# Skip diagonals of a scan layer made by GpSimd and added by TensorE

**Profiler page.** The page is one execution under the profiler, slowest core; times in us unless marked ns, Lnnn a source line. Parts: engine busy times, 40 slices in busy tenths (PEclk is TensorE's granted clock), DMA queues, the critical chain, the costliest instruction groups (busy, mean ns, idle before and its releaser), DMA issues.

```text
span 287.6 us, 5301 instructions; the slowest of 8 cores (284.4 to 287.6 us)
## 1 busy us (share of the span) xinstructions
PE 267.6 (93%) x2117; PEld 170.3 (59%) x2117; DVE 106.6 (37%) x320; ACT 80.7 (28%) x215; POOL 29.2 (10%) x99
## 2 busy tenths in 40 slices
PE   0489999999999999999999999999999899899795
PEld 0477455556555555555556655565656599798461
DVE  0703111232242214123312443142154347858743
ACT  1112221112112211121121112122312248757351
POOL 6200000000000000000000001440000410000020
PEclk9998888888888888888888888999999999999998
DMA  6999999999999999999999999999999600000003
GB/s 153 322 317 344 311 344 346 336 345 340 341 333 330 341 337 349 337 342 342 334 346 343 341 332 327 348 337 343 332 323 268 187 1 2 0 2 1 0 2 146
DMA packets 12856, 75.66 MB, mean 263 GB/s; under 512 B 1696, under 2 KB 2080, under 8 KB 4896
## 3 DMA queue, kind: packets, MB, share of 16 engines
q1 hardware_dynamic: 12832, 75.32, 78.3%
HBM read 74.27 MB, written 1.05 MB: 262 GB/s over the span
## 4 chain that ended last, share of the span: by engine, by line
PE 87%; DVE 6%; DMA 2%; ACT 2%; issue 1%; POOL 0%; SPq 0%; DVEq 0%; ACTq 0%
PE CT_PS L994 47%; PE S_PS L1016 7%; PE CTX_PS L1047 4%; PE PT_PS L1029 4%; PE C_PS L1021 3%; DMA X<-x 2%; PE S_PS L1200 2%; PE CTX_PS L1055 2%; PE CT_PS L1098 1%; PE GEN_PS L1200 1%; DVE K L649 1%; PE GEN_PS L1069 1%; PE S_PS L1105 1%; PE GEN_PS L1062 1%; PE S_PS L1062 1%
## 5 line engine op out<-in xcount | busy, mean ns | idle before, releaser
L994 PE MATMUL CT_PS<-K,WKV 128*64 128x256 f32 x1024 | 142.1, 427 | 0.4 <-ACT CLT L857 0.4
L994 PEld LDWEIGHTS CT_PS<-K,WKV 128*64 128x64 f32 x1024 | 75.0, 151 | 45.6 <-issue 8.7
L474 DVE TENSOR_REDUCE NEGMAX<-S_PS 128x1 f32<-128x257 f32 x32 | 13.5, 421 | 97.1 <-PE S_PS L1016 97.1
L820 ACT ACTIVATE PR<-S_PS,NEGMAX 128x257 f32<-128x257 f32 x32 | 15.2, 476 | 96.4 <-DVE NEGMAX L474 96.4
L813 ACT COPY CT<-CT_PS 128x256 f32<-128x256 f32 x32 | 11.9, 373 | 60.2 <-PE CT_PS L994 60.2
L399 POOL COPY PL<-PR 128x1 f32<-128x1 f32 x32 | 5.9, 184 | 185.1 <-DVE PR L484 185.1
L1016 PE MATMUL S_PS<-CT,QB 128*128 128x257 f32 x64 | 24.4, 466 | 0.1
L1016 PEld LDWEIGHTS S_PS<-CT,QB 128*128 128x128 f32 x64 | 10.7, 210 | 11.2 <-issue 10.9
L1047 PE MATMUL CTX_PS<-PT,C 128*64 128x64 f32 x256 | 15.5, 247 | 0.0
L491 DVE TENSOR_TENSOR PD<-PT_PS,CONSTS 32x512 f32<-32x512 f32 x8 | 5.4, 679 | 26.3 <-PE PT_PS L1036 26.3
L1029 PE MATMUL PT_PS<-CONSTS,PR 128*128 128x128 f32 x64 | 15.1, 322 | 0.0
(11 more groups left out here) (250 smaller groups left out, 279.6 us busy)
## 6 DMA issues: line engine op xcount, KB each, us to landing
K<-ctx SPq DMA_DIRECT2D x62, 1024.0 KB, 21.6
K<-ctx SPq DMA_DIRECT2D x4, 512.0 KB, 19.1
X<-x SPq DMA_DIRECT2D x2, 512.0 KB, 6.4
out<-XN SPq DMA_DIRECT2D x4, 256.0 KB, 2.4
WA<-wa SPq DMA_DIRECT2D x1, 784.0 KB, 24.6
TAPB<-taps SPq DMA_DIRECT2D x1, 616.0 KB, 17.9
WQ<-wq SPq DMA_DIRECT2D x1, 512.0 KB, 8.3
WQK<-wqk SPq DMA_DIRECT2D x1, 512.0 KB, 9.1
```

What stands on the lines that cost most here:

```text
L474: V.reduce_max(NEGMAX[:, i % 2:i % 2 + 1], S_PS[i % 2][:, 0:NKV], AX.X, negate=True).then_inc(max_made, 1)
L820: A.activation(PR[:, i % 2, :], S_PS[i % 2][:, 0:NKV], ACT.Exp, bias=NEGMAX[:, one], scale=1.0, accum_out=SUMS[:, one]).then_inc(exp_made, 1)
L994: last = mm(CT_PS[i % 2][c * LKV:(c + 1) * LKV, 0:KMAIN], WKV[:, e, :], K[:, i % SLOTS, e, c, :], start=e == 0, stop=e == EC - 1)
```

**Timings so far.**

| | before |
|---|---|
| median of the timed runs | 287.64 us |
| the profiled execution's own time | 289.44 us |
| its span on the slowest core, core 5 | 287.6 us |
| spans of the cores | 284.4 to 287.6 us |
| busy in the span: PE, DVE, ACT, POOL | 93%, 37%, 28%, 10% |
| results of the first layer begin on PE | 250.48 us |
| results of the second layer begin on PE | 267.87 us |

**Reference program.**

```python
def _hydra(u, in_w, conv_w, conv_b, dt_bias, A_log, D, fcD_w, norm_w, out_w):
    ...
    xBC = silu(_causal_conv(xBC, conv_w, conv_b))
    xs, Bm, Cm = xBC[..., :DIN], xBC[..., DIN:DIN + DST], xBC[..., DIN + DST:]
    ...
    y_fw = _ssm_scan(x4, dt_fw, A, Bm, Cm)          # h = exp(dt A) h + dt x B;  y = h C
    y_bw = flip(_ssm_scan(flip(x4), dt_bw, A, flip(Bm), flip(Cm)))
    y = y_fw moved one step later + y_bw moved one step earlier
    y = y + xs * repeat(xs @ fcD_w.T + D, HD)       # the skip
    yz = y * silu(z)
    y = yz * rsqrt(mean(yz ** 2) + 1e-5) * norm_w
    return y @ out_w.T
```

**Patch.** GpSimd takes the second group's decays, both additions of the bias row and the skip diagonals DG from VectorE. The skip is no longer added to GH by VectorE: TensorE multiplies XT by DG into the same banks in which it then accumulates XT by W. VectorE makes the skip factors of both groups ahead of the second group's scaled products. On TensorE the products of B and C stand ahead of the gates.

```diff
--- before.py
+++ after.py
@@ -230,7 +230,7 @@
         low_filled, low_made = sem("low_filled"), sem("low_made")
         ht_filled = sem("ht_filled")
         wsum_step, wmean_filled, wn_made = sem("wsum_step"), sem("wmean_filled"), sem("wn_made")
-        base_step = sem("base_step")
+        base_step, bias_added = sem("base_step"), sem("bias_added")
 
         early_exp, gate_step, owt_made, tapw_made, turn_made = (sem(n) for n in (
             "early_exp", "gate_step", "owt_made", "tapw_made", "turn_made"))
@@ -416,6 +416,33 @@
             rstd(1, 1)
             shifts(1)
 
+            def decays(y, g):
+
+                pool.wait_ge(ad_made, y + 1)
+                pool.tensor_tensor(DEC[:, g, :, :, :], *decays_and_reach(g), ALU.mult).then_inc(dec_made[g], 1)
+
+            def with_bias(t):
+
+                if t == 0:
+                    pool.wait_ge(last_w_loaded, 16 * 3)
+                pool.wait_ge(base_step, t + 1)
+                pool.tensor_tensor(X[:, t, :], X[:, t, :], BUP[:, :], ALU.add).then_inc(bias_added, 1)
+
+            def skip_diagonals(y, g):
+
+                pool.wait_ge(gd_made[g], y + 1)
+                pool.tensor_tensor(DG[:, g, :, :], GD[:, g, :].unsqueeze(2).broadcast_to([P, NH, L]),
+                                   OWN.unsqueeze(1).broadcast_to([P, NH, L]), ALU.mult).then_inc(dg_made[g], 1)
+
+            for y in range(LAYERS):
+                decays(y, 1)
+                if y == 0:
+                    with_bias(0)
+                for g in range(GROUPS):
+                    skip_diagonals(y, g)
+                if y == 0:
+                    with_bias(1)
+
             for t in range(TILES):
                 pool.wait_ge(sqx_made, 2 * t + 1)
                 pool.tensor_scalar(VAR[:, t, 2:3], VAR[:, t, t:t + 1], 1.0 / E, EPS, ALU.mult, ALU.add).then_inc(sum_made, 1)
@@ -525,13 +552,6 @@
                     V.tensor_copy(TURN[:, k, k * NH:k * NH + P], IDENT)
                     last = V.tensor_copy(TURN[:, k, P * (1 - k):P * (1 - k) + NH], small("fcd").rearrange("p (k h) -> p k h", h=NH)[:, k, :])
                 last.then_inc(turn_made, 1)
-
-            def with_bias(t):
-
-                if t == 0:
-                    dve.wait_ge(last_w_loaded, 16 * 3)
-                dve.wait_ge(base_step, t + 1)
-                V.tensor_tensor(X[:, t, :], X[:, t, :], BUP[:, :], ALU.add).then_inc(x_added, 1)
 
             def weights():
                 dve.wait_ge(early_exp, 2)
@@ -637,12 +657,6 @@
                 dve.wait_ge(xt_filled[g], y + 1)
                 V.tensor_tensor(GD[:, g, :], XT_PS[g][:, P:P + NH], small("drow"), ALU.add).then_inc(gd_made[g], 1)
 
-            def skip_diagonals(y, g):
-
-                dve.wait_ge(gd_made[g], y + 1)
-                V.tensor_tensor(DG[:, g, :, :], GD[:, g, :].unsqueeze(2).broadcast_to([P, NH, L]),
-                                OWN.unsqueeze(1).broadcast_to([P, NH, L]), ALU.mult).then_inc(dg_made[g], 1)
-
             def scaled_products(y, g):
 
                 dve.wait_ge(gm_made, y + 1)
@@ -652,15 +666,9 @@
                 dve.wait_ge(gh_made[g], y + 1)
                 V.tensor_tensor(GH[:, g, 0, :, :], GH[:, g, 0, :, :], GH[:, g, 1, :, :], ALU.add).then_inc(gs_step[g], 1)
 
-            def with_skip(y, g):
-
-                dve.wait_ge(dg_made[g], y + 1)
-                dve.wait_ge(gs_step[g], 2 * y + 1)
-                V.tensor_tensor(GH[:, g, 0, :, :], GH[:, g, 0, :, :], DG[:, g, :, :], ALU.add).then_inc(gs_step[g], 1)
-
             def kernel_of_steps(y, g):
 
-                dve.wait_ge(gs_step[g], 2 * y + 2)
+                dve.wait_ge(gs_step[g], y + 1)
                 dve.wait_ge(seg_exp[g], y + 1)
                 V.tensor_tensor(W[:, g, :, :], W[:, g, :, :], GH[:, g, 0, :, :], ALU.mult).then_inc(w_made[g], 1)
 
@@ -702,17 +710,14 @@
                         tap(y, step - 2)
                 log_decays(y)
                 tap(y, TAPS - 1)
-                for g in range(GROUPS):
-                    decays(y, g)
-                if y == 0:
-                    with_bias(0)
+                decays(y, 0)
                 reaching_products(y)
-                for g in range(GROUPS):
-                    scaled_products(y, g)
-                    both_ways(y, g)
+                scaled_products(y, 0)
+                both_ways(y, 0)
+                for g in range(GROUPS):
                     skip_factors(y, g)
-                    skip_diagonals(y, g)
-                    with_skip(y, g)
+                scaled_products(y, 1)
+                both_ways(y, 1)
                 for g in range(GROUPS):
                     kernel_of_steps(y, g)
                 for g in range(GROUPS):
@@ -721,8 +726,6 @@
                     linear_part()
                 for g in range(GROUPS):
                     output(y, g)
-                if y == 0:
-                    with_bias(1)
 
 
             def mix(t):
@@ -1261,20 +1264,28 @@
                     last = mm(SEG_PS[g][:, 0:NH * L], SEGM[way], DEC[:, g, way, :, :].rearrange("p h l -> p (h l)"), start=way == 0, stop=way == WAYS - 1)
                 last.then_inc(seg_filled[g], 1)
 
-            def results(y, g):
-                pe.wait_ge(w_made[g], y + 1)
-                pe.wait_ge(xt_made[g], y + 1)
-                if g == 1:
-
-                    pe.wait_ge(xt_made[0], y + 1)
+            def by_head(y, g, kernel, first, last_one):
+
                 for k in range(FT):
                     for b in range(GB):
                         rows = slice(b * L, (b + 1) * L)
                         for half in range(2):
                             h = 2 * k + half
-                            last = mm(Y_PS[g][b][half * HP:(half + 1) * HP, k * L:(k + 1) * L], XT[rows, g, h * HP:(h + 1) * HP], W[rows, g, h, :],
-                                      start=True, stop=True)
-                last.then_inc(y_filled[g], 1)
+                            last = mm(Y_PS[g][b][half * HP:(half + 1) * HP, k * L:(k + 1) * L], XT[rows, g, h * HP:(h + 1) * HP], kernel[rows, g, h, :],
+                                      start=first and k == 0, stop=last_one, skip_group_check=True)
+                return last
+
+            def skips(y, g):
+                pe.wait_ge(dg_made[g], y + 1)
+                pe.wait_ge(xt_made[g], y + 1)
+                if g == 1:
+
+                    pe.wait_ge(xt_made[0], y + 1)
+                by_head(y, g, DG, True, False)
+
+            def results(y, g):
+                pe.wait_ge(w_made[g], y + 1)
+                by_head(y, g, W, False, True).then_inc(y_filled[g], 1)
 
             def out_project(y, g):
 
@@ -1295,13 +1306,13 @@
 
             for y in range(LAYERS):
                 project(y)
+                products(y)
                 gates(y)
-                products(y)
                 by_time(y)
                 for g in range(GROUPS):
                     segments(y, g)
                 if y == LAYERS - 1:
-                    pe.wait_ge(x_added, 3 * TILES)
+                    pe.wait_ge(bias_added, TILES)
                     pe.wait_ge(seg_exp[0], LAYERS)
                     rows_before(0, 0)
                 if y == 0:
@@ -1309,6 +1320,8 @@
                     pe.wait_ge(mid_w_loaded, 32)
                     pe.wait_ge(seg_exp[0], 1)
                     linear_up()
+                for g in range(GROUPS):
+                    skips(y, g)
                 for g in range(GROUPS):
                     results(y, g)
                 for g in range(GROUPS):
```

More of the change, by code:

```diff
@@ L704, in _ @@
                 tap(y, TAPS - 1)
+                decays(y, 0)
+                reaching_products(y)
+                scaled_products(y, 0)
+                both_ways(y, 0)
                 for g in range(GROUPS):
-                    decays(y, g)
-                if y == 0:
-                    with_bias(0)
-                reaching_products(y)
-                for g in range(GROUPS):
-                    scaled_products(y, g)
-                    both_ways(y, g)
                     skip_factors(y, g)
-                    skip_diagonals(y, g)
-                    with_skip(y, g)
+                scaled_products(y, 1)
+                both_ways(y, 1)
                 for g in range(GROUPS):
```

**After the run.** The kernel now needs 0.53% less time.

The changed kernel takes 0.9947 of the time of the kernel before (95% interval 0.9928 to 0.9966): medians 287.24 us (34 runs) against 289.19 us (33 runs beside them). That is 1.5 us (0.0053 of 289.19), between 1.0 and 2.1. The medians lie further apart because the ratio leaves out the executions in which one die ran over 1% longer at a lower clock, or which took over 1.5% more than the fastest, and the medians don't. The prediction's 287.1 us lies beside the measured median, but it was reckoned from 287.64 us, the median of the first two runs of before; as a difference it was 0.5 us, a third of what was measured.

The account below looks back on a forecast made before the run. The prediction took TensorE to set the time around the change: 0.2 us lost in the first layer and 0.7 us gained in the second, net 0.5 us off 287.64, giving 287.1 us, between 286.4 and 288.0 us.

Parts of the forecast that it names:

- The added head products cost 0.70 us per layer: TensorE, directly ahead of the results: one group's added set of head matmuls takes 0.35 us, two take 0.70 us per layer.
- First layer: 0.2 us lost: First layer, TensorE: free at about 249.95, plus 0.70 of added products gives 250.65 to 250.75 against 250.48, 0.2 us lost.
- Second layer: 0.7 us gained: Second layer, TensorE: L1294's issue ends at about 266.45, plus 0.70 gives 267.15 against 267.87, 0.7 us gained.
- W comes 1.7 and 0.7 us earlier, 2.4 in all, so TensorE no longer waits for it: VectorE's W: about 1.7 us earlier by work removed, another 0.7 us because products of B and C no longer follow gates.
- Moving the gates behind the products leaves PE's sum as it is: TensorE's order: placing the gates behind the products of B and C was claimed to leave PE's sum unchanged.
- GpSimd's work fits in its slack: GpSimd's added operations: estimated 0.75 us for 256 elements, about 1.3 us for 512, both fitting before PE needs them.
- The counter-case: Added small matmuls on TensorE cost twice that: 1.0 us more in the first layer, 0.7 in the second, kernel about 288.9.

**Why the prediction was right in direction and short by two thirds.**

**The main cause.** Ahead of the head products TensorE waited for VectorE's W, 0.39 us in the first layer and 1.26 us in the second. The change ends both waits and pays for it with 0.46 us of added head products per layer; this shortens the chain of work on every core by 0.98 us (scan stage 35.07 to 34.09 us; 0.06 in the first layer, the rest in the second). It is also followed by no fall of the clock: in two traces of the kernel before, 5 of 16 cores ran for about 3.4 us at a granted clock of 0.50 soon after the wait of the second layer, which cost such a core 1.3 to 1.6 us; in the changed kernel none of 8 did. Together 1.5 us were measured (ratio 0.9947, interval 0.9928 to 0.9966). That the wait is behind the falls is shown by counts: in the kernels with a wait of 1.26 us or more 8 of 24 cores had one, in those with the wait filled, removed or cut to 0.45 us none of 40. With five products of no use in the wait and nothing else changed, the chain stays at 35.07 to 35.08 us, none of eight cores has the fall, and the kernel takes 0.9948 of before (0.9919 to 0.9977); but part of that ratio is that fewer of its executions had cores with the attention part at a granted clock of 0.81. Of the executions without such a core the medians are 287.86 against 288.81 us, about 1 us less, and of those with one 289.62 (3 executions) against 289.74. The whole change fits this: 286.68 us (20) and 288.78 us (10), against 288.81 (10) and 289.74 (14) of the kernel before, is 2.1 and 1.0 us less, the chain and about 1 us of clock in the one case and the chain alone in the other. These last times of before were taken in another session, so how the 1.5 us split is made likely by this and not shown.

**The added head products cost 0.70 us per layer.** Mis-sized. From the first head product to the first output projection a layer takes 1.17 us before and 1.63 after, so they cost 0.46. The 0.35 us is the distance from the first set to the second in the kernel before, and it holds two things besides work: the start of the stream, and a wait for the second group's W, which ended at 250.76 us, 0.05 us before its set began. In the changed kernel the four sets stand without a pause; the second and the third take 0.23 us each.

**First layer: 0.2 us lost.** It gained 0.06. The added products begin at 12.11 us of the layer, where TensorE was forecast to be free, against 12.63 for the results before; the error is the size of the head products.

**Second layer: 0.7 us gained.** It gained 0.93 to the first output projection. TensorE's stream was named as the bound and is: the head products begin right behind the identity product of X.

**W comes 1.7 and 0.7 us earlier, 2.4 in all, so TensorE no longer waits for it.** The conclusion held, the size did not. The W for which TensorE waits ends 0.8 us earlier in the first layer (11.79 us of the layer in place of 12.58) and 1.9 in the second (10.72). In the first layer VectorE's own operations took longer beside GpSimd's, one scaled product 1.92 us in place of 0.69; with the decays and bias rows back on VectorE, W ended there at 11.12. The order alone brings the gain: with only the order of the products changed, and all of VectorE's work left in place, W comes 0.3 and 0.9 us earlier and the stage is 33.88 us, 0.21 shorter than with the whole change; with everything but the order it is 34.22. The gains don't add up. With the order alone W still sets the time, behind waits of 0.13 and 0.45 us. Moving the skip to TensorE ends these waits and puts 0.46 us of products in their place, so on top of the order it costs 0.26 us in the first layer (13.48 to 13.74 us to the first projection) and brings 0.05 in the second (12.92 to 12.87).

**Moving the gates behind the products leaves PE's sum as it is.** Nearly. With the gates ahead, all else as in the changed kernel, the transposes take 0.24 us longer, 1.14 in place of 0.90, because those of the second group stand behind the masked products; 0.06 us per layer of it came out at the end.

**GpSimd's work fits in its slack.** It did, though the sizes were off: 0.88 us for 256 elements where 0.75 was estimated, 1.04 for 512 where it was 1.3. Moving the decays and bias rows was worth nothing in the stage: put back on VectorE, they leave it at 34.09 us.

**The step that is missing.** The prediction counted only work and waits on core 5, at an unchanged clock. Nothing in it asked what the wait of 1.26 us does to the clock behind it, and core 5 didn't show it; cores 0, 2 and 3 of the same trace did, with stages of 36.4 to 36.7 us against 35.1. The counter-case, that the added products cost twice as much and the kernel takes 288.9 us, was the opposite of what came: they cost less. Its sum was also off: twice the cost is 0.70 us more per layer, which gives 288.5 us and leaves the second layer even.

The Trainium skill (TensorE: Matmul & The Clock Gate, Part 1: The HAM clock gate) says that TensorE's clock is set to 1.2 or 2.4 GHz by how busy the engine has been recently. The traces of the kernel before agree on the cores with a fall: 1.00 ahead of the wait, 0.50 behind it, 1.00 again after about 3.4 us of steady work. On 11 of the 16 cores the same wait brought no fall, and what sets these apart is not shown.

**What to carry to other kernels.**

Where two engines hand work back and forth, first try a change of order on the one whose stream carries the stage: one moved line shortened the stage here by 1.19 us, taking work off VectorE and adding some to TensorE by 0.86, and both together by 0.98, less than the first alone. Price a wait of TensorE by more than its length: look at the granted clock of all cores in the microseconds behind it, since the slowest core sets the time and the one on the page need not be the one that shows the fall. Where such a wait can't be removed, a few products of no use in it may be worth trying: here they gave about 1 us in the executions in which all cores ran the attention part at the full clock, and none in the others. Compare executions of the same clock with each other before a difference of this size is given to a cause.

**What the runs showed of the hardware.**

A single wait of 1.26 us, followed by 0.8 us of 64x64 products and a wait of 0.37 us, was followed by the lower clock on 5 of 16 cores; with waits of 0.45 us or less there it was seen on none of 40. Making the wait 2.17 us did not make the fall more frequent (3 of 8), but once longer: one core lost 2.8 us (38.46 against 35.66). Which core is hit differed from trace to trace, and none was hit whose attention part ran at 0.81.

In the changed kernel some of VectorE's operations with two inputs in SBUF wait for GpSimd's operations on such inputs. DVE and POOL, core 7 of after, first layer:

```profile
240.76 1.39 DVE L634 TENSOR_TENSOR K<-AD,CONSTS 128x512 f32<-128x512 f32 x1
...
242.99 1.92 DVE L663 TENSOR_TENSOR K<-DT,K 128x512 f32<-128x512 f32 x1
244.94 0.43 DVE L667 TENSOR_TENSOR K<-K 128x256 f32<-128x256 f32 x1
```
```profile
240.55 1.04 POOL L422 TENSOR_TENSOR K<-AD,CONSTS 128x512 f32<-128x512 f32 x1 [6.40 <-DVE AD L628]
241.55 2.80 POOL L429 TENSOR_TENSOR X<-X,K 128x1024 f32<-128x1024 f32 x1
```

The scaled product takes 1.92 us in place of 0.69 and ends 0.56 us behind GpSimd's bias addition (244.35); the decays of the first group, L634, also end 0.56 us behind GpSimd's decays (241.59), as if the work of both had begun only then. GpSimd's bias addition takes 2.80 us here and 2.35 the second time, when no such operation of VectorE runs. The Trainium skill (SBUF — State Buffer, SBUF: two separate sides) has a port pair that the two engines share by an exclusive lock held for the whole of an instruction; these rows agree. It cost the kernel nothing here: the first group's W still ended 0.8 us before its products began (11.79 and 12.63 us of the layer), and with the decays and bias rows back on VectorE the stage was the same, 34.09 us.
